# Turning both normalised activations with VectorE block transposes and SBUF-to-SBUF DMAs, and running the down projection one step later

## Chip, cores and metric

The kernel runs on 1 core of one Trainium2 chip. The metric is device time in microseconds (us), the median of three runs. The engines are TensorE (PE, its weight loads PEld), VectorE (DVE), ScalarE (ACT), GpSimd (POOL) and SyncE (SP), which issues most of the DMAs. Each engine runs its own list of instructions in order and waits on semaphores.

## The reference, cut

```
for each of 8 batches, x is [512 tokens, 256]; W = 128
x = x + attn(layernorm(x)) ; x = x + ffn(layernorm(x))      # no affine part in the norms

attn: q, k, v = split(x @ w_attn.T); q = q / W; blocks of 128 tokens
      each block sees its own keys and those of the block before
      sim = q @ k.T, 0 outside the causal window; a = relu(sim) ** 2
      out = (a @ v) @ w_o.T
ffn:  ternary weights round(w / mean|w|) clipped to -1..1
      hidden = sigmoid(x @ w1.T) * (x @ w2.T)                # 704 wide
      out = hidden @ w3.T
```

## The kernel before, in words

All eight batches lie in SBUF (`xs`). The products with w_attn are folded beforehand: `m_hi`, `m_lo` are q's and k's weights multiplied, `wvo` v's and w_o's. Matmul operands are in a 32-bit format that rounds, so each is kept as a rounded high part (a copy on ACT) and a low part, the difference (DVE for what comes from PSUM, POOL for the hidden values). A batch of attention is: the normalised x (`xn1`, tokens on partitions) turned to `xT_hi`, `xT_lo` (channels on partitions); z = M x (`z_products`); u = x W (`u_products`); `scores`; mask; squares; `attend`, whose result DVE adds to `xs` (`add_attention`) while it takes the statistics of the second norm. Then `xn2`, turned to `x2T_hi`, `x2T_lo`, feeds the ffn: `up(f, n)` for n = 0 to 5 (five chunks of 128 hidden channels, n = 5 a tail of 64), `gates` (sigmoid on ACT), `hidden` (the product on DVE), `hid_high` on ACT, `hid_low` on POOL, `down(f, n)`.

`turn` makes the turned tiles: eight 128x128 transposes on TensorE for each norm's output, four of them into one PSUM bank.

The eight PSUM banks are two `a_bank` (every stage of the attention and the turns, in rotation: `a_take` waits on `a_drained` until the last content of the bank has been read), four `up_bank`, two `d_bank` for the down projection.

A step is written out by hand on each engine. `step(a, f)` with f = a - 1 runs the attention of batch a between the ffn chunks of batch f. Step 1 (`begun`) stands apart, since the third ternary weight is made ready within it; steps 2 to 6 are a loop; step 7 looks no batch ahead. The last ffn follows alone. In the step before, `down(f, 0)` to `down(f, 5)` stand at the end, and around them the turns of batch a + 1's x and batch a's x2.

What sets the order are these waits: `up(f, n)` waits for `hidden(f, n-2)`, which frees its bank; `gates(f, n)` for `up(f, n)`; `hidden(f, n)` for `gates(f, n)` and for `hid_low(f, n-2)`; `scores` half h for z's low parts and, through `a_take`, for the u low part of half h; SP stores batch b when both halves of `add_ffn(b)` are done.

Of the kernel before, what the change touches and what calls it, by code (L numbers as in the profile page):

```python
# [38 lines left out]
A_USES = 12  # L39


# [5 lines left out]
def turn_of(b, stage, last):  # L47

    if isinstance(b, int) and (b, stage) in FIRST_TURNS:
        return FIRST_TURNS[b, stage]  # L50
    if stage == XT:
        return b * A_USES - 2
    if stage == X2T:
        return b * A_USES + (10 if isinstance(b, int) and b == last else 12)
    return b * A_USES + 2 + 2 * stage


def highs_of(b, stage, last):

    if isinstance(b, int) and (b, stage) in FIRST_HIGHS:  # L60
        return FIRST_HIGHS[b, stage]
    if stage == XT:
        return b * 8 - 2
    if stage == X2T:
        return b * 8 + (6 if isinstance(b, int) and b == last else 8)
    return b * 8 + 2 + 2 * stage


def build(nc, x, w_attn, w_o, w1, w2, w3, out):
# [16 lines left out]
    with ExitStack() as ctx:  # L86
# [37 lines left out]
        xn1, xn2 = sb("xn1", [P, NB, D]), sb("xn2", [P, NB, D])  # L124
        xT_hi, xT_lo = sb("xT_hi", [P, KD, T], F32R), sb("xT_lo", [P, KD, T], F32R)
# [42 lines left out]
        stored = sem("stored")  # L168
        waits_alone = sem("waits_alone")
# [48 lines left out]

        def xblk(b, j, n=1):

            return xs[:, bass.ds(b * XB + j * D, n * D)]
# [3 lines left out]
        def _(sp):  # L225
# [16 lines left out]
            with sp.Fori(0, B - 1) as i:  # L242

                sp.wait_ge(out_ready, 2 * i + 2)
                dst = out_dram[:, bass.ds(i, 1)].rearrange("p o j d -> p (o j) d")
                src = xs[:, bass.ds(i * XB, XB)].rearrange("p (j d) -> p j d", j=NB)
                sp.dma_start(dst, src).then_inc(stored, 16)

# [8 lines left out]
        def _(pe):  # L257
# [40 lines left out]
            def z_products(b):  # L298

                x_hi, x_lo = xT_of(b)  # L300
                for m in range(KD):
                    bk = a_take(b, ZT, m, need=XT)
# [45 lines left out]
            def up(b, n):  # L348
# [4 lines left out]
                if n == 0:  # L353

                    pe.wait_ge(a_drained, turn_of(b, X2T, B - 1) + 2)
# [104 lines left out]
            def step(a, f, ahead, begun=False):  # L460

                if not begun:
                    z_products(a)
                up(f, 0)
                if not begun:
                    u_products(a)
                if begun:

                    pe.wait_ge(ternary_ready, 6)
                    pe.wait_ge(below3_ready, 2)  # L470
                    turn_ternary((len(FILLS12), len(FILLS12) + 1))
                up(f, 1)
                if begun:
                    turn_ternary((len(FILLS12) + 2,))
                up(f, 2)
                scores(a)
                up(f, 3)
                up(f, 4)
                attend(a)
                if begun:  # L480

                    pe.wait_ge(prep_drained, N_FILLS)
                down(f, 0)
                up(f, 5)
                if ahead:
                    turn(a + 1, XT, xn1, xn1_ready)
                down(f, 1)
                down(f, 2)
                down(f, 3)

                if ahead:
                    down(f, 4, (0,))
                    turn(a, X2T, xn2, xn2_ready, (0,))
                    down(f, 4, (1, 2))
                    turn(a, X2T, xn2, xn2_ready, (1,))
                    down(f, 4, (3,))
                else:
                    turn(a, X2T, xn2, xn2_ready)
                    down(f, 4)
                down(f, 5)  # L500

            step(1, 0, True, begun=True)
            with pe.Fori(2, B - 1) as i:
                step(i, i - 1, True)
            step(B - 1, B - 2, False)
            last = B - 1
            for n in range(NU):
# [10 lines left out]
        def _(act):  # L518
# [9 lines left out]
            def z_high(b):  # L528
                high_pair(b, ZT, lambda m: z_hi[:, m, :])
# [92 lines left out]
            def step(a, f, ahead, begun=False):  # L622
                if not begun:
                    z_high(a)
                gates(f, 0)
                if not begun:
                    u_high(a, (0,))
                hid_high(f, 0)
                if not begun:
                    u_high(a, (1,))  # L630
                if begun:
                    drain_ternary((len(FILLS12), len(FILLS12) + 1))
                for n in (1, 2):
                    gates(f, n)
                    hid_high(f, n)
                    if begun and n == 1:
                        drain_ternary((len(FILLS12) + 2,))
                squares(a, 0)
                squares(a, 1)
# [4 lines left out]
                if ahead:  # L644
                    x_high(a + 1)
                hid_high(f, 5)
                tail_stack(f)
                x2_high(a)

            step(1, 0, True, begun=True)  # L650
            with act.Fori(2, B - 1) as i:
                step(i, i - 1, True)
            step(B - 1, B - 2, False)
            last = B - 1
            for n in range(NU - 1):
# [10 lines left out]
        def _(dve):  # L666
# [22 lines left out]
            def x_low(b):  # L689
                for k in range(KD):  # L690
                    low(b, XT, k, xT_of(b)[0][:, k, :], xT_of(b)[1][:, k, :])

# [116 lines left out]
            def step(a, f, ahead, begun=False):  # L809
                if not begun:  # L810
                    z_low(a)
                hidden(f, 0)
# [4 lines left out]
                if not begun:  # L817
                    u_low(a)
                hidden(f, 1)
                if ahead:  # L820
                    normalise(a + 1, mv1, rstd1, rstd1_ready, a + 3, xn1, xn1_ready)
                hidden(f, 2)
                mask(a, 0)
                mask(a, 1)
                hidden(f, 3)
                hidden(f, 4)
                add_attention(a)
                normalise(a, mv2, rstd2, rstd2_ready, a * 2 + 1, xn2, xn2_ready, (0, 1))
                hidden(f, 5)
                normalise(a, mv2, rstd2, rstd2_ready, a * 2 + 2, xn2, xn2_ready, (2, 3))  # L830
                if ahead:
                    x_low(a + 1)
                x2_low(a)
                add_ffn(f)

            step(1, 0, True, begun=True)
            with dve.Fori(2, B - 1) as i:
                step(i, i - 1, True)
            step(B - 1, B - 2, False)
            last = B - 1  # L840
            for n in range(NU):
# [10 lines left out]
        def _(pool):  # L852
# [66 lines left out]
            def step(a, f, ahead):  # L919
                hid_low(f, 0)  # L920
                if ahead:
                    inv_std1(a + 1)
                hid_low(f, 1)
                hid_low(f, 2)
                at_low(a)
                hid_low(f, 3)
                hid_low(f, 4)
                inv_std2(a)
                hid_low(f, 5)

            step(1, 0, True)
            with pool.Fori(2, B - 1) as i:
                step(i, i - 1, True)
# [26 lines left out]
```

## Time and profile before

| | |
|---|---|
| median of three runs | 250.73 us (250.66 to 250.84) |
| profiled execution, span | 249.0 us |
| TensorE busy | 241.9 us, 97% |
| VectorE busy | 169.3 us, 68% |
| ScalarE busy | 126.8 us, 51% |
| GpSimd busy | 117.1 us, 47% |

The span runs from the first to the last instruction of one profiled execution; the median is 1.7 us above it and also covers what lies around the span. Busy times overlap. Matmuls are pipelined, so the pace of TensorE is read from start to start and not from a record's duration; the same holds, to a smaller degree, on DVE and ACT.

### The profile page before, as it was taken

Reading aid. Unit: us, or ns where it says so; the run is one execution under the profiler, and the core shown is the slowest. Engines: PE = TensorE matmul, PEld = TensorE weight load, DVE = VectorE, ACT = ScalarE, POOL = GpSimd, SP = SyncE. Lnnn points to the kernel's source line nnn. Section 1 sums busy time; section 2 is a strip of 40 time slices with the busy share of each in tenths; the row PEclk is TensorE's granted clock in tenths of the full one; section 3 lists DMA queues with packets and bytes.
Section 4 is the critical chain, followed back from the end, with each engine's and each line's share of the span. In section 5 each row is a group of like instructions: output and inputs, shape, how many; then the busy total and the mean of one; then the engine's idle time right before and its main releaser. Section 6 shows DMA issues by size and latency. Waiting matters only on the chain.

```text
span 249.0 us, 4807 instructions
## 1 busy us (share of the span) xinstructions
PE 241.9 (97%) x1594; PEld 217.8 (87%) x1594; DVE 169.3 (68%) x376; ACT 126.8 (51%) x226; POOL 117.1 (47%) x132
## 2 busy tenths in 40 slices
PE   7899989999999999999999999999999999999994
PEld 6789877899888988899888988899888998899884
DVE  3689997677684966777684966767684974457353
ACT  2576476645437534645446534546356444644460
POOL 2622794673067704574067613475057622565250
PEclk9999999999999999999999999999999999999999
DMA  7963450000200010000200001000200002000202
GB/s 224 345 200 106 149 170 1 1 3 1 84 3 0 1 65 21 0 0 0 84 0 0 0 33 51 0 0 0 84 0 0 0 3 81 0 3 0 84 3 84
DMA packets 11307, 11.75 MB, mean 47 GB/s; under 512 B 416, under 2 KB 11040, under 8 KB 11296
## 3 DMA queue, kind: packets, MB, share of 16 engines
q1 hardware_dynamic: 10480, 10.81, 13.5%
q10 hardware_dynamic: 816, 0.79, 0.9%
q8 instruction: 7, 0.11, 0.2%
q14 instruction: 4, 0.03, 0.0%
HBM read 7.41 MB, written 4.19 MB: 47 GB/s over the span
## 4 chain that ended last, share of the span: by engine, by line
PE 89%; DVE 4%; DMA 2%; ACT 1%; issue 1%; POOL 1%; SPq 0%; POOLq 0%
PE up L364 33%; PE a_bank L294 33%; PE d_bank L387 16%; PE a_bank L285 4%; DMA wat<-in_L_attn_w_attn_dram 2%; PE d_bank L410 2%; DVE z_lo L687 1%; DVE above L778 1%; DVE below L778 1%; ACT x2T_hi L523 1%; POOL rstd L859 1%; DVE x2T_lo L687 1%; ACT w12T L576 0%; PE up L285 0%; PE d_bank L402 0%
## 5 line engine op out<-in xcount | busy, mean ns | idle before, releaser
L874 POOL TENSOR_TENSOR hid_lo<-hid,hid_hi 128x512 fp32r<-128x512 f32 x39 | 50.9, 1305 | 95.0 <-ACT hid_hi L562 95.0
L364 PE MATMUL up<-x2T_hi,w12T 128*128 128x512 f32 x176 | 69.7, 396 | 0.8 <-ACT w12T L576 0.6
L364 PE MATMUL up<-x2T_lo,w12T 128*128 128x512 f32 x176 | 69.6, 396 | 0.0
L739 DVE TENSOR_TENSOR hid<-up,gate 128x512 f32<-128x512 f32 (+1 forms) x48 | 33.0, 687 | 45.7 <-ACT gate L553 45.4
L562 ACT ACTIVATE hid_hi<-hid 128x512 fp32r<-128x512 f32 x40 | 25.2, 630 | 31.5 <-DVE hid L739 31.5
L387 PE MATMUL d_bank<-w3T,hid_hi 128*128 128x256 f32 x160 | 40.7, 291 | 0.0
L364 PEld LDWEIGHTS up<-x2T_hi,w12T 128*128 128x128 f32 x176 | 33.1, 188 | 8.0 <-ACT w12T L576 0.8
L364 PEld LDWEIGHTS up<-x2T_lo,w12T 128*128 128x128 f32 x176 | 33.0, 188 | 7.0
L387 PE MATMUL d_bank<-w3T,hid_lo 128*128 128x256 f32 x160 | 39.1, 281 | 0.0
L553 ACT ACTIVATE gate<-up 128x512 f32<-128x512 f32 x40 | 23.5, 587 | 19.7 <-PE up L364 19.6
L681 DVE TENSOR_SCALAR xn<-xs,mv,rstd 128x256 f32 (+1 forms) x64 | 29.2, 507 | 2.1 <-POOL rstd L859 1.3
L387 PEld LDWEIGHTS d_bank<-w3T,hid_hi 128*128 128x128 f32 x160 | 30.2, 189 | 0.1
L387 PEld LDWEIGHTS d_bank<-w3T,hid_lo 128*128 128x128 f32 x160 | 30.2, 189 | 0.1
L669 DVE BATCH_NORM_STATS2 stats<-xs 128x6 f32 (+1 forms) x64 | 23.3, 415 | 4.2 <-DMA xs<-in_L_attn_x_dram 3.0
L881 POOL TENSOR_TENSOR at_lo<-sc_sq,at_hi 128x512 fp32r<-128x512 f32 (+1 forms) x16 | 19.3, 1227 | 8.2 <-ACT at_hi L545 8.1
L859 POOL TENSOR_TENSOR rstd<-veps,neg_half 128x2 f32<-128x2 f32 (+1 forms) x25 | 20.6, 824 | 2.1
L523 ACT ACTIVATE z_hi<-a_bank 128x512 fp32r<-128x512 f32 x16 | 9.6, 597 | 16.1 <-PE a_bank L294 16.1
L687 DVE TENSOR_TENSOR x2T_lo<-a_bank,x2T_hi 128x512 fp32r<-128x512 f32 x16 | 10.9, 690 | 9.3 <-ACT x2T_hi L523 9.3
L294 PE MATMUL a_bank<-u_hi,at_hi 128*128 128x256 f32 x56 | 16.0, 286 | 0.4 <-DVE z_lo L687 0.4
L294 PE MATMUL a_bank<-wvo_hi,xT_hi 128*128 128x256 f32 x56 | 15.8, 283 | 0.0
L294 PE MATMUL a_bank<-z_hi,xT_hi 128*128 128x256 f32 x56 | 15.8, 283 | 0.0
L294 PE MATMUL a_bank<-z_hi,xT_lo 128*128 128x256 f32 x56 | 15.8, 282 | 0.0
(126 smaller groups left out, 513.9 us busy)
## 6 DMA issues: line engine op xcount, KB each, us to landing
xs<-in_L_attn_x_dram SPq DMA_DIRECT2D x7, 512.0 KB, 4.2
out_dram<-xs SPq DMA_DIRECT2D x7, 512.0 KB, 2.9
w_n<-in_L_ffn_w_dram SPq DMA_DIRECT2D x2, 640.0 KB, 5.9
w_n<-in_L_ffn_w_dram SPq DMA_DIRECT2D x1, 704.0 KB, 8.1
wat<-in_L_attn_w_attn_dram SPq DMA_DIRECT2D x1, 512.0 KB, 5.7
out_dram<-xs SPq DMA_DIRECT2D x2, 256.0 KB, 2.2
xs<-in_L_attn_x_dram ACTq DMA_DIRECT2D x1, 256.0 KB, 3.6
xs<-in_L_attn_x_dram SPq DMA_DIRECT2D x1, 256.0 KB, 3.2
```

Of the source, the lines that this page charges most:

```text
L294: last = pe.matmul(out_ap, l, r, start=(at == 0), stop=(at == n - 1))
L364: last = pe.matmul(up_bank[n % 2][g][:, :], w12T[:, k, c, :], part[:, k, :], start=(at == 0), stop=(at == 2 * KD - 1))
L387: last = pe.matmul(d_bank[j // 2][:, (j % 2) * D:(j % 2 + 1) * D], part, w3T[:, n, :], start=(n == 0 and j % 2 == 0 and q == 0), stop=(n = ...
L553: g = act.activation(gate[:, n % 2, :], up_bank[n % 2][0][:, :], ACT.Sigmoid)
L562: act.activation(hid_hi[:, n, :], hid[:, n % 2, :], ACT.Copy).then_inc(hid_hi_ready, 1)
L669: dve.bn_stats(stats[:, j, :], xblk(b, j)).then_inc(stats_done, 1)
L681: dve.tensor_scalar(xn[:, j, :], xblk(b, j), mv[:, j, 0:1], rstd[:, j:j + 1], ALU.subtract, ALU.mult).then_inc(xn_ready, 1)
L687: dve.tensor_tensor(dst, bank_of(b, stage, h)[:, :], hi.bitcast(F32), ALU.subtract).then_inc(a_drained, 1)
L739: dve.tensor_tensor(hid[rows, n % 2, :], up_bank[n % 2][1 if n < HC else 0][rows, :], gate[rows, n % 2, :], ALU.mult).then_inc(hid_ready, 1)
L859: pool.tensor_tensor(rstd[:, blocks], veps[:, blocks], neg_half[:, blocks], ALU.pow).then_inc(rstd_ready, 1)
L874: pool.tensor_tensor(o, i, h.bitcast(F32), ALU.subtract).then_inc(hid_lo_ready, 1)
L881: pool.tensor_tensor(at_lo[:, h, cols], sc_sq[:, h, cols], at_hi[:, h, cols].bitcast(F32), ALU.subtract).then_inc(at_lo_ready, 1)
```

## The change

Batches 0 and 1 of the first norm, and batches 0 and 7 of the second, keep the transposes on TensorE. For the others:

- DVE turns the whole of `xn` (128 partitions by 1024) in blocks of 32x32 by one instruction (`turn1`, `turn2`), which reads with a stride of four elements and writes `turned1` or `turned2`.
- SP issues four SBUF-to-SBUF DMAs (`spread`): each takes the 32 partitions of one quarter of `turned` and lays four runs of 256 elements of each on 128 partitions of the raw tile (`xT_raw`, which lies in the room of `wat`, or `x2T_raw`).
- ACT copies the raw tile to the high part (`x_high_landed`, `x2_high_landed`), in place of the PSUM bank; POOL makes x's low part (`x_low_landed`), DVE x2's (`x2_low_landed`).

The first `step(a)` in the diff is TensorE's. The step is written anew on all engines: `step(a)` runs the attention of batch a, the ups of f = a - 1 and the downs of g = a - 2. The downs stand between z, u and scores; the ups stand after them in two runs of three with `attend` between. The first step runs no down; two halves of a down stand behind step 7, around the turn of batch 7.

```diff
+            def turn_blocks(dst, src):
+                return dve.transpose(dst[:, :].rearrange("p (m g r) -> p m g r", m=4, r=32),
+                                     src[:, :, :].rearrange("p j (k c m) -> p m (j k) c", c=32, m=4))
+            def spread(raw, turned, landed):
+                for q in range(4):
+                    sp.dma_start(raw[:, q * D:(q + 1) * D],
+                                 turned[32 * q:32 * q + 32, :].rearrange("c (m e) -> c m e", e=D)).then_inc(landed, 16)
...
+            spread1(2)
+            spread2(1)
+            spread1(3)
+            store(0)
+            with sp.Fori(1, B - 3) as i:
+                spread2(i + 1)
+                spread1(i + 3)
+                store(i)
...
+            def x_high_landed(b):
+                act.wait_ge(xT_landed, (b - 1) * 64)
+                for k in range(KD):
+                    act.activation(in_order(xT_hi, k), landed_as(xT_raw, k), ACT.Copy).then_inc(x_hi_ready, 1)
...
+            def step(a):
+                f, g = a - 1, a - 2
+                z_products(a)
+                down(g, 0)
+                down(g, 1)
+                u_products(a)
+                down(g, 2)
+                down(g, 3)
                 scores(a)
+                down(g, 4)
+                down(g, 5)
+                for n in (0, 1, 2):
+                    up(f, n)
+                attend(a)
+                for n in (3, 4, 5):
+                    up(f, n)
...
+            last = B - 1
+            for n in (0, 1, 2):
+                down(last - 1, n)
+            turn(last, X2T, xn2, xn2_ready)
+            for n in (3, 4, 5):
+                down(last - 1, n)
```

On POOL the step is now: `hid_low(g,5)`, the inverse root of norm 1, `at_low(a)`, then `hid_low(f,0)`, x's first low part, `hid_low(f,1)`, x's second low part, `hid_low(f,2)`, the two inverse roots of norm 2, `hid_low(f,3)` and `hid_low(f,4)`.

DVE, the end of a step. Before, `hid` is the product of a chunk, `xs<-a_bank,xs` the addition of the attention, `stats` and `mv` the statistics of the second norm:

```order
L739 TENSOR_TENSOR hid<-up_1,gate 128x512 x2
L722 TENSOR_TENSOR xs<-a_bank,xs 128x512
L669 BN_STATS stats<-xs 128x6 x2
L722 TENSOR_TENSOR xs<-a_bank,xs 128x512
L675 BN_AGGR mv<-stats 128x2 x2
L669 BN_STATS stats<-xs 128x6 x2
L675 BN_AGGR mv<-stats 128x2 x2
L681 TENSOR_SCALAR xn<-xs,mv,rstd 128x256 x2
L739 TENSOR_TENSOR hid<-up_0,gate 64x512
L681 TENSOR_SCALAR xn<-xs,mv,rstd 128x256 x2
```

The same place in the changed kernel:

```order
L834 TENSOR_TENSOR hid<-up_1,gate 128x512 x3
L817 TENSOR_TENSOR xs<-a_bank,xs 128x512
L736 BN_STATS stats<-xs 128x6 x2
L817 TENSOR_TENSOR xs<-a_bank,xs 128x512
L742 BN_AGGR mv<-stats 128x2 x2
L736 BN_STATS stats<-xs 128x6 x2
L742 BN_AGGR mv<-stats 128x2 x2
L834 TENSOR_TENSOR hid<-up_1,gate 128x512
L748 TENSOR_SCALAR xn<-xs,mv,rstd 128x256 x4
L762 STREAM_TRANSPOSE turned<-xn 128x1024
L834 TENSOR_TENSOR hid<-up_1,gate 128x512
L834 TENSOR_TENSOR hid<-up_0,gate 64x512
```

Chunk 3 moved behind the addition, chunk 4 behind the norm and the turn.

ACT, the ffn part of a step. Before, from the second pair of squares on:

```order
L545 ACTIVATE at_hi<-sc_pos 128x384
L553 ACTIVATE gate<-up_0 128x512
L562 ACTIVATE hid_hi<-hid 128x512
L553 ACTIVATE gate<-up_0 128x512
L562 ACTIVATE hid_hi<-hid 128x512
L556 ACTIVATE gate<-up_0 64x512
L523 ACTIVATE xT_hi<-a_bank 128x512 x2
L564 ACTIVATE tail_hi<-hid 64x512
L568 ACTIVATE tail_st<-hid 64x512
```

In the changed kernel, from there on (`wat` is the room of the raw x tile):

```order
L599 ACTIVATE at_hi<-sc_pos 128x384
L607 ACTIVATE gate<-up_0 128x512
L616 ACTIVATE hid_hi<-hid 128x512
L574 ACTIVATE xT_hi<-wat 128x512 x2
L607 ACTIVATE gate<-up_0 128x512
L616 ACTIVATE hid_hi<-hid 128x512
```

x's high part moved from behind gate 5 to a place between the first chunk and gate 1, and it waits there for the DMAs. The tail's two copies moved into the next step, between the two copies of z.

DVE, the front of a step in the changed kernel:

```order
L754 TENSOR_TENSOR z_lo<-a_bank,z_hi 128x512 x2
L736 BN_STATS stats<-xs 128x6 x4
L742 BN_AGGR mv<-stats 128x2 x4
L754 TENSOR_TENSOR u_lo<-a_bank,u_hi 128x512
L748 TENSOR_SCALAR xn<-xs,mv,rstd 128x256 x4
L754 TENSOR_TENSOR u_lo<-a_bank,u_hi 128x512
L785 TENSOR_TENSOR x2T_lo<-x2T_raw,x2T_hi 128x512 x2
L810 SCALAR_TENSOR_TENSOR sc_pos<-a_bank,cap 128x512
L810 SCALAR_TENSOR_TENSOR sc_pos<-a_bank,cap 128x384
L762 STREAM_TRANSPOSE turned<-xn 128x1024
```

The normalisation now stands between the two halves of u's low part, which were next to each other before.

## Rows read from the trace of the kernel before

**Rows 1.** The page: span, busy times, granted clock, chain by engine, one costly group.

```profile
span 249.0 us, 4807 instructions
...
PE 241.9 (97%) x1594; PEld 217.8 (87%) x1594; DVE 169.3 (68%) x376; ACT 126.8 (51%) x226; POOL 117.1 (47%) x132
...
PEclk9999999999999999999999999999999999999999
...
PE 89%; DVE 4%; DMA 2%; ACT 1%; issue 1%; POOL 1%; SPq 0%; POOLq 0%
...
L881 POOL TENSOR_TENSOR at_lo<-sc_sq,at_hi 128x512 fp32r<-128x512 f32 (+1 forms) x16 | 19.3, 1227 | 8.2 <-ACT at_hi L545 8.1
```

**Rows 2.** The chain in order of time: start us, us, what (x matmuls).

```profile
36.47 2.13 PE up L364 x8
...
60.98 2.86 PE a_bank L294 x12
...
202.40 2.86 PE a_bank L294 x12
...
209.95 3.73 PE up L364 x16
213.69 2.87 PE a_bank L294 x24
```

**Rows 3.** Timeline of TensorE around a group of transposes: start us, us, what.

```profile
139.66 1.03 PE L285 MATMUL a_bank<-ident,xn 128*128 128x128 f32 x8
...
140.66 0.28 PE L387 MATMUL d_bank<-w3T,hid_lo 128*128 128x256 f32 x1
```

**Rows 4.** Timeline of DVE in the same step; the releaser of idle time in brackets.

```profile
123.71 1.40 DVE L669 BATCH_NORM_STATS2 stats<-xs 128x6 f32 x4
125.26 0.38 DVE L675 BATCH_NORM_AGGREGATE mv<-stats 128x2 f32<-128x6 f32 x4 [0.15 <-DVE stats L669]
...
128.34 2.35 DVE L681 TENSOR_SCALAR xn<-xs,mv,rstd 128x256 f32 x4
...
136.38 0.69 DVE L739 TENSOR_TENSOR hid<-up,gate 128x512 f32<-128x512 f32 x1 [1.18 <-ACT gate L553]
136.99 0.68 DVE L722 TENSOR_TENSOR xs<-a_bank,xs 128x512 f32 x1
...
140.22 0.25 DVE L675 BATCH_NORM_AGGREGATE mv<-stats 128x2 f32<-128x6 f32 x2
...
141.93 0.73 DVE L681 TENSOR_SCALAR xn<-xs,mv,rstd 128x256 f32 x2
142.58 1.28 DVE L687 TENSOR_TENSOR xT_lo<-a_bank,xT_hi 128x512 fp32r<-128x512 f32 x2
```

**Rows 5.** Timeline of ACT in the same step.

```profile
135.23 0.63 ACT L562 ACTIVATE hid_hi<-hid 128x512 fp32r<-128x512 f32 x1 [0.76 <-DVE hid L739]
135.77 0.58 ACT L553 ACTIVATE gate<-up 128x512 f32<-128x512 f32 x1
137.11 0.63 ACT L562 ACTIVATE hid_hi<-hid 128x512 fp32r<-128x512 f32 x1 [0.76 <-DVE hid L739]
...
141.95 0.63 ACT L564 ACTIVATE tail_hi<-hid 64x512 fp32r<-64x512 f32 x1 [0.38 <-DVE hid L739]
142.61 0.63 ACT L568 ACTIVATE tail_st<-hid 64x512 fp32r<-64x512 f32 x1
```

**Rows 6.** Timeline of POOL in the same step.

```profile
126.50 1.04 POOL L859 TENSOR_TENSOR rstd<-veps,neg_half 128x4 f32<-128x4 f32 x1
129.16 1.38 POOL L874 TENSOR_TENSOR hid_lo<-hid,hid_hi 128x512 fp32r<-128x512 f32 x1 [1.63 <-ACT hid_hi L562]
```

**Rows 7.** DMA issues of the page: count, KB each, us from issue to landing.

```profile
xs<-in_L_attn_x_dram SPq DMA_DIRECT2D x7, 512.0 KB, 4.2
...
out_dram<-xs SPq DMA_DIRECT2D x2, 256.0 KB, 2.2
```

**Rows 8.** Timeline of SP's issues at the start.

```profile
1.28 0.46 SPq L228 DMA_DIRECT2D wat<-in_L_attn_w_attn_dram  x1
```

More of the change, by code:

```diff
@@ L458, in _, with first_step @@
             turn_ternary(range(3, len(FILLS12)))
[L460 to L475, printed above, removed]
+            def first_step():
+                up(0, 0)
+                scores(1)
+                up(0, 1)
+                pe.wait_ge(ternary_ready, 6)
+                pe.wait_ge(below3_ready, 2)
+                turn_ternary((len(FILLS12), len(FILLS12) + 1))
+                up(0, 2)
+                turn_ternary((len(FILLS12) + 2,))
+                attend(1)
+                for n in (3, 4, 5):
+                    up(0, n)
+                pe.wait_ge(prep_drained, N_FILLS)
@@ L500, in step @@
[L500 to L505, printed above, removed]
-            last = B - 1
+                for n in (3, 4, 5):
+                    up(f, n)
+            first_step()
+            step(2)
+            with pe.Fori(3, B - 1) as i:
+                step(i)
+            step(B - 1)
+            last = B - 1
+            for n in (0, 1, 2):
+                down(last - 1, n)
@@ L643, in step @@
                 gates(f, 5)
[L644 to L653, printed above, removed]
+            first_step()
+            step(2, True)
+            with act.Fori(3, B - 1) as i:
+                step(i, True)
+            step(B - 1, False)
             last = B - 1
+            hid_high(last - 1, 5)
+            tail_stack(last - 1)
+            x2_high(last)
             for n in range(NU - 1):
@@ L807, in _, with norm2, first_step, step @@
             compare(above3[:, :, H:H3], w3_n[:, :, HC * P:H], thr, 2, ALU.is_gt)
[L809 to L812, printed above, removed]
+            def norm2(a):
+                normalise(a, mv2, rstd2, rstd2_ready, a * 2 + 1, xn2, xn2_ready, (0, 1))
+                normalise(a, mv2, rstd2, rstd2_ready, a * 2 + 2, xn2, xn2_ready, (2, 3))
+            def first_step():
+                hidden(0, 0)
+                mask(1, 0)
+                mask(1, 1)
+                wait_alone(dve, x_loaded, 48)
+                block_stats(2, stats1, stats1_done)
+                moments(2, stats1, stats1_done, mv1, mv1_ready)
+                hidden(0, 1)
+                normalise(2, mv1, rstd1, rstd1_ready, 4, xn1, xn1_ready)
+                turn1(2)
+                hidden(0, 2)
+                add_attention(1)
+                hidden(0, 3)
+                norm2(1)
+                turn2(1)
+                hidden(0, 4)
+                hidden(0, 5)
+            def step(a, ahead):
+                f, g = a - 1, a - 2
+                z_low(a)
                 if ahead:
```

216 lines of the change are left out of this document (136 added, 80 removed).

## The prediction, on record before the result

> **What bounds the kernel now.** First the page: TensorE is busy 97% of the span, the next engine 68%, and the chain that ended last is 89% TensorE [rows 1]. Then the chain in order of time: a middle step runs from one z product to the next, and five of them take 202.40 - 60.98 = 141.4 us, 28.28 us each [rows 2]. Inside a step I found no gap on TensorE. So a microsecond of matmul saved is one saved as long as the other engines keep up, and DVE and ScalarE (ACT) have 32% and 49% of idle time, which is slack only if it lies where the new order needs it. The sum is made against the span of 249.0 us; the median 250.73 lies 1.7 above it, and I add differences to the median.
>
> **What it removes.** Eight transposes push the next matmul back by 140.66 - 139.66 = 1.00 us, where a plain matmul takes 0.12 (2.87/24), so eight cost 0.88 [rows 2, 3]. Twelve such groups go (x of batches 2 to 7, x2 of batches 1 to 6): 12 x 0.88 = **10.6 us** of TensorE. A step's matmuls are then 28.28 - 1.76 = 26.5 us. The other matmuls are only moved.
>
> **What it adds, off TensorE.** Per step two DVE block turns of 1024 elements, four DMAs for each, two ACT copies and two low parts from SBUF in place of PSUM; x's low parts move to POOL. No block turn is in the trace. From a subtraction of 512 elements at 0.69 us and a pair of 256-wide normalisations at 0.65 [rows 4], a fixed part near 0.15 and 1 ns an element give 1.25 us (the next instruction 1.15 after its start). Bounds: 1.0 and, at half rate, 2.4. For the four DMAs: an issue on SP takes 0.46 us and a hop, 0.48, the smallest quiet transfer of 256 KB lands 2.2 us after its issue, a 512 KB load 4.2 [rows 7, 8]. So turn to landing is 3 x 0.48 + 2.2 and two hops of 0.1, about **3.9 us**; bounds 3.4 and 6.0 (3 x 0.6 + 4.2).
>
> **Where the new order closes a ring.** Every engine runs in its own order, so I follow one step from the start of `hidden(f,3)` to that of the next batch, with these hops, start to start: hid to hid_hi 0.73 [rows 4, 5], hid_hi to the next gate 0.54, gate to hid 0.61.
> - `hidden(f,3)` now stands behind all of `add_attention`, and `hidden(f,4)` behind `norm2` and `turn2`. The second pair of norms starts 1.5 after `hidden(f,3)` (1.71 from the aggregates [rows 4], which now start 0.23 before it), 0.65, turn 1.15, then hid 4, hid_hi, gate 5, hid 5 (1.88): 5.2.
> - ACT must do the tail's high part, its stack (0.66) and its own 0.63 before the second z_hi; z_lo is 0.6 later: 0.73 + 0.66 + 0.63 + 0.6 takes it to 7.8 [rows 5].
> - DVE: z_lo 0.61, statistics 1.55; aggregates to norm 1.97 (the 1.71 of a pair plus 0.26, an estimate for the wider power, 1.04 long [rows 4, 6]): 11.9. Normalise, two pairs: 13.2. Only then the second u_lo, 0.75 with its hop: 14.0. The second half of the scores waits for it, since it takes the bank.
> - TensorE: half the scores 1.43, down 4 and 5 with 12 x 0.12, up 0 with half of 3.73 [rows 2]: 18.7. Then 0.27 to the gate (a matmul's record outlives its issue pace by 0.16, plus a hop), 0.71 to hid (0.61 and an idle engine's 0.1), 0.73 and 0.54: at 20.95 ACT reaches `x_high_landed`.
> - Two copies 1.08, gate 1, hid 1, hid_hi 1, gate 2, hid 2 (0.61 + 0.73 + 0.54 + 0.61): 24.5. Then 0.61, and `add_attention` 3.48 (136.99 to 140.22 and 0.25 [rows 4]): **28.6**. `up(f,5)` waits for that `hidden(f,3)`.
>
> So the ring takes 28.6 us even if no DMA is waited for: longer than the 26.5 of the matmuls, and longer than a step takes now. With the DMAs: the second mask starts 0.25 after the scores end at 15.4, turn1 at 16.2, it ends at 17.45, x has landed at 21.35, 0.4 after ACT wants it. Behind that wait stand gates 1 to 5 on ACT, for them hidden on DVE, for that the ups. A step is **29.0 us**, 2.5 of stall, at the second u half, the second scores half and above all up 5. turn2's DMAs have until the second u_hi, some 3 us of slack over 3.9, and cost nothing; the stores and the load loop on SP stand behind or ahead of the spreads at no cost while that holds.
>
> A page states a rule that speaks against the turn: the Trainium skill, SBUF — State Buffer (Door 1: The DMA port swizzle), says that reads in which each access crosses into a new 16-byte line pay a penalty, for fp32 from a stride of four elements. The block turn reads xn with just that stride. No row here shows such a read; what it would do is the third case below.
>
> **The first step.** up 0 of batch 0 ends at 38.6 [rows 2]. Then: scores to 41.5; up 1, the ternary groups, up 2 and attend follow on TensorE. The second mask runs 41.7 to 42.3, the statistics to 43.85; ACT's squares of that mask end at 43.5, POOL's second `at_low` (a little over 1.0, the row's mean being 1.23 with the wider half [rows 1]) at 44.7, the inverse root, which stands behind it, at 46.0. From 46.0 DVE normalises batch 2, and POOL's `hid_low` runs beside it; in the loop that makes four norms last 2.35 instead of 1.3 [rows 4, 6]. So turn1 runs from 48.3 to 49.5, x lands at 53.4, two copies and gate 3 follow, `hidden(0,3)` starts at 55.1. up 5 needs its end (0.7) and takes 0.9, z of batch 2 starts at 56.9 as the chain counts, against 54.0 without waits (60.98 less 5.2 of down and 1.76): **2.9 us** of stall. The low parts on POOL stand behind `inv_std2` and may hold z until 57.7, but step 2's ring begins at 55.1 and does not feel it.
>
> The longer norms agree with the Trainium skill, SBUF — State Buffer (Who interferes with whom): a VectorE instruction in a two-port mode and a GpSimd instruction exclude each other for their whole length. By it the x2 low parts, now with two SBUF inputs, could wait for POOL too; POOL is idle where they stand.
>
> **The last steps.** Step 7 has no norm, turn1 or x_high ahead. It keeps the late z_lo: 0.8. The x2 of batch 7 stays on TensorE, with down 3 to 5 as cover; its low part is 0.2 later than now.
>
> **Sum.** 2.9 + 5 x 2.5 + 0.8 + 0.2 = 16.4 us of new stall, against 10.6 of matmuls gone: +5.8, 250.7 + 5.8 = **256.5 us**.
>
> **Rivals.**
> 1. TensorE stays the bound. For it: 97% busy now, and DVE idle for a third of the span. 250.7 - 10.6 = 240.1. Against it: the ring. The result is faster than before only if the ring is below (10.6 - 3.9)/5 + 26.5 = 27.8 us, so 0.8 less than my 28.6 with no DMA wait at all. 25 hops of some 0.05 too much would do half of that. 13%, and most of that nearer 248 than 240.
> 2. The ring as summed: 62%, between 252 and 263.
> 3. The turn runs at half rate, 2.4 us, by strided reads. turn2 adds 1.15 to the ring, and x lands at 16.2 + 1.15 + 2.4 + 3.9 = 23.65, 1.55 after ACT wants it: 31.3 us a step, stalls 4.1 + 24 + 1 = 29: 269. 10%.
> 4. The DMAs take 6.0 from turn to landing: 31.1 us a step, 5.0 + 23 + 1: 269. The sources are 32 partitions each, which no transfer in the trace has. Points between (5.0 gives 263) are as likely as the end. 8%.
> 5. Gain and stall cancel, within 0.5 of now: 7%, 3 of it inside 0.2%.
>
> **How the numbers follow.** The likeliest case gives 256.5. Taking both ends of the unknown costs, and leaving out 1 in 10 on each side, the range is 247.5 to 268. About 0.2%, 0.5 us, is what can be told from no change. Faster 0.13, same 0.03, slower 0.84.
>
> **What would show it.** Right: TensorE's busy time falls by about 10 us while the span grows; step length (z to z) 29; DVE waits at hid for ACT gate, and ACT at xT_hi for a DMA of half a us per step; TensorE's largest waits are up 5 for hid and the second scores for u_lo. Turn about 1.25 us; from its end to xT_hi 3.9. Wrong: steps of 26.5 with no wait on TensorE (case 1), turns over 2 us (3), or ACT waiting over 2 us for xT (4). It would also fail if the granted clock, full in every slice now [rows 1], fell in the stalls.

## The result, and the profile after

The changed kernel takes 282.36 us in the median (280.85 to 283.21, four runs), the kernel before 250.75 in the same comparison: ratio 1.123 [1.117, 1.129]. It is slower, as forecast, but by 31.6 us and not by 5.8, and it lies above the forecast's range (247.5 to 268). The profiled execution has a span of 280.5 us, 31.5 above that of before. Executions of one kernel can lie up to 2 us apart (most of the kernel before at 250.3 to 251.2, some at 252.1 to 252.6), so differences are judged by the intervals of the ratios.

The page of the changed kernel, against [rows 1] and [rows 7]: span, TensorE's busy time, the granted clock in 40 slices, the chain by engine, three groups (busy, mean ns, idle before and releaser) and the new DMAs (count, KB each, us to landing).

```profile
span 280.5 us, 4570 instructions
...
PE 244.3 (87%) x1498; PEld 213.2 (76%) x1498; DVE 188.3 (67%) x376; ACT 126.4 (45%) x226; POOL 130.3 (46%) x144
...
PEclk9999999959999979999999899999799999999999
...
DVE 24%; issue 23%; PE 18%; POOL 17%; ACT 9%; DMA 4%; SPq 1%; DVEq 1%; POOLq 1%; ACTq 0%
...
L407 PE MATMUL up<-x2T_hi,w12T 128*128 128x512 f32 x176 | 71.8, 408 | 18.1 <-DVE hid L834 17.0
...
L748 DVE TENSOR_SCALAR xn<-xs,mv,rstd 128x256 f32<-128x256 f32 (+1 forms) x64 | 32.3, 558 | 7.3 <-POOL rstd L980 6.9
...
L762 DVE STREAM_TRANSPOSE turned<-xn 128x1024 f32<-128x1024 f32 x12 | 24.6, 2051 | 1.4 <-DVE xn L748 1.0
...
wat<-turned SPq DMA_DIRECT2D x24, 128.0 KB, 2.7
```

No engine is the bound any more: TensorE's share of the chain fell from 89% to 18%, and the chain now runs round all engines. This is what a closed ring looks like on the page. Three entries already speak against the working: a block turn takes 2.05 us and not 1.25, the normalisations' mean is 558 ns (507 on the page of before), and five slices of the clock stand at 8 or below. TensorE's busy time did not fall by the 10 us of the 96 transposes that are gone (1594 records to 1498) but rose by 2.4. A matmul right behind a wait has a longer record, and so has every matmul at a lower clock (0.79 and 0.63 us in the rows on the clock below, for 0.40); how the difference divides between the two was not separated.

The waits of the changed kernel: who waited for whom, us in total, times, the longest.

```profile
PE up L407 <- DVE hid L834: 17.0, 11, 4.4
...
ACT xT_hi L574 <- DMA wat<-turned: 14.0, 6, 3.4
...
PE a_bank L331 <- DVE z_lo L754: 10.7, 11, 2.4
```

One turn of the ring on DVE, in the order of [rows 4]: start us, us, what, idle time before it and what ended it.

```profile
157.41 0.69 DVE L834 TENSOR_TENSOR hid<-up,gate 128x512 f32<-128x512 f32 x1
158.02 2.57 DVE L748 TENSOR_SCALAR xn<-xs,mv,rstd 128x256 f32 x4
160.74 2.03 DVE L762 STREAM_TRANSPOSE turned<-xn 128x1024 f32<-128x1024 f32 x1
162.68 0.67 DVE L834 TENSOR_TENSOR hid<-up,gate 128x512 f32<-128x512 f32 x1
164.66 0.68 DVE L834 TENSOR_TENSOR hid<-up,gate 64x512 f32<-64x512 f32 x1 [1.32 <-ACT gate L610]
...
167.32 0.69 DVE L754 TENSOR_TENSOR z_lo<-a_bank,z_hi 128x512 fp32r<-128x512 f32 x1 [1.34 <-ACT z_hi L565]
...
171.44 1.38 DVE L748 TENSOR_SCALAR xn<-xs,mv,rstd 128x256 f32 x4 [1.02 <-POOL rstd L980]
...
175.68 2.05 DVE L762 STREAM_TRANSPOSE turned<-xn 128x1024 f32<-128x1024 f32 x1
...
184.27 0.69 DVE L834 TENSOR_TENSOR hid<-up,gate 128x512 f32<-128x512 f32 x1 [4.30 <-ACT gate L607]
...
190.18 0.69 DVE L834 TENSOR_TENSOR hid<-up,gate 128x512 f32<-128x512 f32 x1
```

The same stretch on ACT, where x's high part waits for the last DMA:

```profile
182.50 1.16 ACT L574 ACTIVATE xT_hi<-wat 128x512 fp32r<-128x512 f32 x2 [1.87 <-DMA wat<-turned]
```

On SP, whose queue issues the four DMAs:

```profile
177.75 2.50 SPq L255 DMA_DIRECT2D wat<-turned  x4
```

And on POOL, beside the second norm:

```profile
158.85 1.27 POOL L995 TENSOR_TENSOR hid_lo<-hid,hid_hi 128x512 fp32r<-128x512 f32 x1
```

Laid beside the forecast ring, segment by segment (start to start, us):

| segment | forecast | trace | difference |
|---|---|---|---|
| hidden(f,3) to turn2 | 2.15 | 3.33 | +1.18 |
| turn2 to hidden(f,4) | 1.15 | 1.94 | +0.79 |
| to hidden(f,5) | 1.9 | 1.98 | +0.1 |
| to the second z_lo | 2.6 | 2.66 | +0.06 |
| to norm 1 of the next x | 4.1 | 4.12 | 0 |
| to turn1 | 4.3 | 4.24 | -0.06 |
| turn1 to xT_hi | 5.15 | 6.82 | +1.67 |
| xT_hi to hidden(f,3) | 7.65 | 7.68 | 0 |
| sum | 29.0 | 32.77 | +3.8 |

Three segments hold nearly all of the error. Of turn1's 1.67, 0.80 is the turn itself; 0.87 lies between its end and the copy (177.73 to 182.50, 4.77 us for the forecast's 3.9). The SP row tells why: four issues take 2.50 us, 0.63 from one to the next where the working had 0.48, and the last lands 2.7 later.

The step itself, from z product to z product, is (225.22 - 59.30)/5 = 33.18 us in this trace, the five between 32.4 and 33.6, and 28.29 before. The two rows of TensorE's timeline that bound those five steps:

```profile
59.30 0.63 PE L331 MATMUL a_bank<-xT_hi,m_hi 128*128 128x512 f32 x1
...
225.22 0.39 PE L331 MATMUL a_bank<-xT_hi,m_hi 128*128 128x512 f32 x1
```

### The profile page after: what moved, and what is told of

Read it like the earlier page. It is cut to its first block, busy times and chain, and to the rows that moved or that the text cites. A ratio compares the mean times of both kernels' runs of the same rounds, so it can differ in the third digit from the quotient of the medians.

```text
span 280.5 us, 4570 instructions
## 1 busy us (share of the span) xinstructions
PE 244.3 (87%) x1498; PEld 213.2 (76%) x1498; DVE 188.3 (67%) x376; ACT 126.4 (45%) x226; POOL 130.3 (46%) x144
## 4 chain that ended last, share of the span: by engine, by line
DVE 24%; issue 23%; PE 18%; POOL 17%; ACT 9%; DMA 4%; SPq 1%; DVEq 1%; POOLq 1%; ACTq 0%
DVE xn L748 8%; PE up L407 7%; PE a_bank L331 6%; POOL rstd L980 5%; POOL hid_lo L995 5%; DVE hid L834 4%; POOL xT_lo L1043 3%; POOL at_lo L1002 3%; PE d_bank L430 3%; DMA wat<-turned 2%; DVE stats L736 2%; DMA wat<-in_L_attn_w_attn_dram 2%; DVE x2T_lo L785 2%; DVE turned L762 2%; ACT tail_st L622 2%
## 5 line engine op out<-in xcount | busy, mean ns | idle before, releaser
L407 PE MATMUL up<-x2T_hi,w12T 128*128 128x512 f32 x176 | 71.8, 408 | 18.1 <-DVE hid L834 17.0
L834 DVE TENSOR_TENSOR hid<-up,gate 128x512 f32<-128x512 f32 (+1 forms) x48 | 32.8, 684 | 53.9 <-ACT gate L607 44.3
L430 PE MATMUL d_bank<-w3T,hid_hi 128*128 128x256 f32 x160 | 38.9, 281 | 0.0
L748 DVE TENSOR_SCALAR xn<-xs,mv,rstd 128x256 f32<-128x256 f32 (+1 forms) x64 | 32.3, 558 | 7.3 <-POOL rstd L980 6.9
L430 PEld LDWEIGHTS d_bank<-w3T,hid_hi 128*128 128x128 f32 x160 | 30.2, 189 | 0.4
L331 PE MATMUL a_bank<-wvo_hi,xT_hi 128*128 128x256 f32 x56 | 18.4, 328 | 10.3 <-DVE z_lo L754 10.3
L736 DVE BATCH_NORM_STATS2 stats<-xs 128x6 f32<-128x256 f32 (+1 forms) x64 | 23.3, 415 | 4.3 <-DMA xs<-in_L_attn_x_dram 3.1
L762 DVE STREAM_TRANSPOSE turned<-xn 128x1024 f32<-128x1024 f32 x12 | 24.6, 2051 | 1.4 <-DVE xn L748 1.0
L331 PEld LDWEIGHTS a_bank<-wvo_hi,xT_hi 128*128 128x128 f32 x56 | 11.9, 213 | 12.3 <-DVE z_lo L754 12.1
L598 ACT ACTIVATE sc_sq<-sc_pos 128x512 f32<-128x512 f32 (+1 forms) x16 | 9.2, 574 | 22.3 <-DVE sc_pos L810 21.9
L1043 POOL TENSOR_TENSOR xT_lo<-wat,xT_hi 128x512 fp32r<-128x512 f32 x12 | 15.3, 1283 | 8.0 <-ACT xT_hi L574 8.0
L565 ACT ACTIVATE u_hi<-a_bank 128x512 fp32r<-128x512 f32 x16 | 9.6, 598 | 17.7 <-PE a_bank L331 17.7
```

The source lines that it names most:

```text
L331: last = pe.matmul(out_ap, l, r, start=(at == 0), stop=(at == n - 1))
L407: last = pe.matmul(up_bank[n % 2][g][:, :], w12T[:, k, c, :], part[:, k, :], start=(at == 0), stop=(at == 2 * KD - 1))
L430: last = pe.matmul(d_bank[j // 2][:, (j % 2) * D:(j % 2 + 1) * D], part, w3T[:, n, :], start=(n == 0 and j % 2 == 0 and q == 0), stop=(n = ...
L736: dve.bn_stats(stats[:, j, :], xblk(b, j)).then_inc(stats_done, 1)
L748: dve.tensor_scalar(xn[:, j, :], xblk(b, j), mv[:, j, 0:1], rstd[:, j:j + 1], ALU.subtract, ALU.mult).then_inc(xn_ready, 1)
L762: return dve.transpose(dst[:, :].rearrange("p (m g r) -> p m g r", m=4, r=32), src[:, :, :].rearrange("p j (k c m) -> p m (j k) c", c=32, ...
```

## The experiments

Each is compared with the kernel before, and the ratios have 95% intervals. "z to z" is the mean of the five middle steps, taken as above. A ratio compares all executions of the same rounds, so it can differ a little from the quotient of the medians shown.

| kernel | us | ratio | z to z |
|---|---|---|---|
| before | 250.75 | 1 | 28.29 |
| changed | 282.36 | 1.123 [1.117, 1.129] | 33.18 |
| changed, no DMAs | 269.46 | 1.075 [1.070, 1.080] | 30.70 |
| changed, turn reads unit stride | 270.66 | 1.081 [1.075, 1.087] | 31.33 |
| changed, x copies later | 277.91 | 1.109 [1.104, 1.115] | 31.81 |
| changed, x low parts narrow | 280.80 | 1.122 [1.115, 1.128] | 32.77 |
| new order alone | 255.68 | 1.019 [1.014, 1.025] | 28.80 |
| new order, chunk 3's low part narrow | 250.70 | 0.998 [0.995, 1.000] | 28.20 |
| changed, two repairs | 267.32 | 1.063 [1.058, 1.067] | 30.66 |
| old order, x alone turned | 250.97 | 1.001 [0.998, 1.004] | 28.34 |
| the same, permuted norm | 251.77 | 1.004 [1.000, 1.007] | 28.42 |
| x alone turned, tail on DVE | 248.83 | 0.990 [0.986, 0.994] | 27.84 |
| both | 248.30 | 0.991 [0.988, 0.994] | 27.91 |

### What the DMAs cost

```diff
-                for q in range(4):
-                    sp.dma_start(raw[:, q * D:(q + 1) * D], ...).then_inc(landed, 16)
+                sp.sem_inc(landed, 64)
```

> Left out: the four SBUF-to-SBUF DMAs of both turns; SP raises the landed semaphores by itself as soon as a turn is done, so the raw tiles hold other data. Everything else as in the changed kernel. Theory (a ring of hand-ordered instructions, 32.8 us a step in the trace, in which ScalarE waits for x's DMAs at 182.50 although it could have gone on at 180.54): each of five steps gets 2.0 us shorter, the first step 3.1: 282.4 - 13 = 269.5 us, steps of 30.8. Rival (the DMAs are the whole trouble): steps of 26.5 and about 245. Rival (TensorE's stalls and its lower clock feed themselves): hardly a change in the rest of the step, but the clock back at full and 260 or less.

Measured 269.46 us, 12.9 less than the changed kernel and as the ring gave, and turn2 of two late steps starts 31.04 apart (151.53 and 182.57). So the DMAs are worth 12.9 us together, and the ring is still 2.8 us longer than a step of before without them.

### What the stride of the turn costs

```diff
-   src[:, :, :].rearrange("p j (k c m) -> p m (j k) c", c=32, m=4)
+   src[:, :, :].rearrange("p j (k m c) -> p m (j k) c", c=32, m=4)
```

> Changed in what it computes: the block turns read xn with a stride of one element in place of four, so the elements land elsewhere. Same number of elements, same DMAs. If the stride of 16 bytes makes the turn last 2.05 us, it falls to about 1.25, turn2 and turn1 each take 0.8 off the ring, and the time is 282.4 - 5 x 1.6 - 0.8 = 273.6 us. If the turn costs some 2 ns an element whatever the stride, nothing changes: 282.4.

The turns of this kernel, grouped:

```profile
L762 DVE STREAM_TRANSPOSE turned<-xn 128x1024 f32<-128x1024 f32 x12 | 14.9, 1240 | 1.4 <-DVE xn L748 1.0
```

1.24 us where the stride of four elements made it 2.05, and 270.66 us: 11.7 less. Five steps give 5 x (33.18 - 31.33) = 9.3 of it, the first step 1.5 (its z product stands at 57.78 for 59.30), the end the rest. The expectation, 273.6, was 2.9 too high: it took 1.6 us from a step, and the mean step lost 1.85. The steps that this change leaves are 31.2 to 31.6 us long. The size first expected for a turn, 1.25, was right for a turn that reads neighbours.

### Moving the x copies out of the ring's way

```diff
 (ACT)
-                    if ahead and n == 0:
+                    if ahead and n == 2:
 (POOL)
-                    if ahead and n < KD:
-                        x_low_landed(a + 1, n)
+                if ahead:
+                    for k in range(KD):
+                        x_low_landed(a + 1, k)
```

> Same result as the changed kernel. ScalarE copies the landed x behind the high part of chunk 2 in place of chunk 0, and GpSimd's two low parts move behind hid_low(f,2). Ring theory: the wait for the DMAs (2.0) and the two copies (1.1) leave the ring, but GpSimd's two low parts now stand ahead of the inverse roots of norm 2 and give some 1.5 back: steps of 31.0 to 31.5, 274 us. If only engine totals mattered: no change.

277.91 us: 4.5 less, not the 8 expected. ACT's wait for the DMAs is gone but for the first one (3.0 us), and DVE's waits for POOL's inverse roots rose from 6.9 to 15.6 us. Most of the gain is in the first of the five steps (29.59); the last three are 31.8 to 32.9, and the part behind the last z product is 2.4 us longer than in the changed kernel. POOL in one step of this kernel:

```profile
150.14 2.56 POOL L1043 TENSOR_TENSOR xT_lo<-wat,xT_hi 128x512 fp32r<-128x512 f32 x2
```

And DVE:

```profile
153.73 0.74 DVE L748 TENSOR_SCALAR xn<-xs,mv,rstd 128x256 f32 x2 [1.49 <-POOL rstd L980]
154.75 1.71 DVE L748 TENSOR_SCALAR xn<-xs,mv,rstd 128x256 f32 x2 [0.28 <-POOL rstd L980]
```

The two low parts now stand directly ahead of the inverse root of norm 2, and DVE waits 1.5 us for it. The work was moved out of one queue's critical place into another's.

### What lengthens the second norm

norm2 takes 2.57 to 2.60 us in steps 2 to 6 of the changed kernel (3.00 in step 1), norm1 1.38. First suspect: x's low parts on POOL, made 16 elements wide instead of 512.

```diff
-   pool.tensor_tensor(in_order(xT_lo, k), landed_as(xT_raw, k), ...)
+   pool.tensor_tensor(in_order(xT_lo, k)[:, :, :, 0:1], landed_as(xT_raw, k)[:, :, :, 0:1], ...)
```

> Left out: 31 of 32 columns of x's low parts on GpSimd (the instructions stay, 16 elements wide in place of 512). Ring theory: the second norm stands in the ring, and lasts 3.3 us from hidden(f,3) to the turn in place of 2.15 because GpSimd's rstd and hid_low are late and share the port with it; with 2.4 us less on GpSimd ahead of them the step loses about 1.0 to 1.2: 276 to 277 us. If GpSimd has no part in it: 282.4.

A miss: 280.80 us, within 2 us of the changed kernel, and the norm of steps 2 to 6 is as long as ever (2.58 to 2.60). These low parts are not what holds it.

Then the new order alone: no DMAs, as in the first of these runs, and a turn of one block of 32x32 (0.2 us).

```diff
-                return dve.transpose(dst[:, :].rearrange("p (m g r) -> p m g r", m=4, r=32), ...)
+                return dve.transpose(dst[:, 0:32], src[:, 0, 0:32])
```

> Left out: the DMAs, as in the run without them, and all of both block turns but one block of 32x32. What is left is the new order of the step with turning that costs nothing on any engine: TensorE has no transposes, DVE no turns. Rival (the turning and its DMAs make the loss, the order is sound): 240 to 242 us. Ring theory: the order alone closes a ring of 29.2 us a step (31.0 without the DMAs, less 1.85 for turn2; turn1 is then off the ring), above the 28.3 of before: 269.5 - 5 x 1.85 - 1.9 = 258.3 us.

255.68 us. With turning as good as free and all twelve groups of transposes gone, the new order is still slower than the kernel before, by 1.4% at the least. Its step late in the run is 29.1 us; the forecast ring without DMAs and with a turn of 0.2 would have been 27.6, and 28.8 with the norm at its measured length. The expectation had the step (29.2), but its 258.3 us came out 2.6 too high, mostly because the first of the five steps takes 27.32.

The second suspect is POOL's low part of chunk 3, which in the changed kernel starts 0.8 us after the norm does (158.85 against 158.02 above). In this pair of runs it is the only difference:

```diff
+                if narrow:
+                    o, i, h = o[:, 0:8], i[:, 0:8], h[:, 0:8]
...
-                hid_low(f, 3)
+                hid_low(f, 3, narrow=ahead)
```

> Left out: as in the run with the order alone, and in steps 2 to 6 all but 8 columns of the low part of chunk 3 on GpSimd. In the trace the second norm lasts 2.59 us, as hid_low(f,3) starts 1.43 behind hidden(f,3), in its midst; making x's low parts narrow did not change that. If it is this instruction that holds the norm: norm 1.5, steps 1.1 shorter, 258.3 - 5.5 = 252.8 us. If the norm is slow for another reason: 258.3.

250.70 us, 5.0 less than with the full low part; 5.5 was expected. The second norm in the order alone:

```profile
140.60 2.60 DVE L746 TENSOR_SCALAR xn<-xs,mv,rstd 128x256 f32 x4
```

And with chunk 3's low part narrow:

```profile
139.70 1.54 DVE L746 TENSOR_SCALAR xn<-xs,mv,rstd 128x256 f32 x4
```

The norm is shorter by 1.06 us and the step by 1.05 (29.09 to 28.04, late steps). So a POOL subtraction of 1.3 us beside four normalisations holds them up for 1.06. The Trainium skill, SBUF — State Buffer (Who interferes with whom), states the rule that the shared port pair belongs to one of the two for its whole instruction while the other waits; the 1.06 us for a subtraction of 1.3 agree with it.

Laid in a chain, the runs account for the whole loss: 282.36 without the DMAs is 269.46 (12.9 less), without the block turns 255.68 (13.8), without chunk 3's low part beside norm2 250.70 (5.0). At the end of the chain the kernel is no faster than before, although the 10.6 us of transposes are gone: its late step is 28.04 us for 26.5 of matmuls. That remainder is the new order's own ring.

### Two repairs of the changed kernel

The norms write each output where a unit-stride turn wants it, and POOL waits with chunk 3's low part until norm2 is done.

```diff
+                    if spread:
+                        o = o.rearrange("p (k m c) -> p k c m", m=4, c=32)
+                        i = i.rearrange("p (k c m) -> p k c m", m=4, c=32)
...
+                wait_alone(pool, xn2_ready, (a + 1) * NB)
                 hid_low(f, 3)
```

> The changed kernel with two repairs and the reference's full computation: the norms write their outputs in the permuted place so that the turns read with unit stride (1.24 us for a turn instead of 2.05), and POOL waits for the second norm's outputs before it makes the low part of hidden chunk 3, so that it does not hold the norm (2.57 us, 1.54 when alone). The theory of the ring: step 32.8 - 2 x 0.8 - 1.0 = 30.2 us, and about 6 x 2.6 = 16 us less than the changed kernel: about 266 us, ratio 1.06. Rival: POOL's chunk 3, now later, is wanted by the down projection or pushes POOL's own chain (low part of chunk 4, powers) back, and the step stays at 31 or over: 270 us or more.

267.32 us, 15.0 less than the changed kernel and 1.3 above what the ring gave; it is still slower than the kernel before. Both norms of a step, and a turn:

```profile
151.27 1.84 DVE L752 TENSOR_SCALAR xn<-xs,mv,rstd 128x256 f32 x4
153.25 1.25 DVE L766 STREAM_TRANSPOSE turned<-xn 128x1024 f32<-128x1024 f32 x1
...
163.16 1.55 DVE L752 TENSOR_SCALAR xn<-xs,mv,rstd 128x256 f32 x4 [1.02 <-POOL rstd L984]
```

The permuted writes are not free: four norms take 1.55 us where they took 1.38, and 1.84 where the undisturbed ones took 1.54. That is 0.47 a step, as much as lies between the expected 30.2 and the measured 30.66. But the expectation started from a step of 32.8 and the mean was 33.18, so this agreement can be chance. Of the rival, that the later chunk 3 pushes POOL's own work back, the step shows nothing: POOL waits again before chunk 4 (1.16 us) and before the tail (0.71), and the longest waits of TensorE are still up for hid.

### Keeping the old order

If the order is at fault, turning in the old order should win. Here x alone is turned by DVE and DMAs (48 transposes fewer), in an idle stretch of DVE, and nothing else moves.

```diff
-                turn(a + 1, XT, xn1, xn1_ready)
...
                 mask(a, 1)
+                if ahead:
+                    turn1(a + 1)
...
-                    x_high(a + 1)
+                    x_high_landed(a + 1)
...
-                x_low(a + 1)
+                x_low_landed(a + 1)
```

> Same result as the reference. The kernel before, its order and its down projection in the same step; only x of batches 2 to 7 is turned by DVE blocks and four DMAs, with the turn behind the masks (DVE idles there 2.15 us before chunk 3) and both copies where the PSUM copies stood. Six groups of transposes go. If a turn of 2.05 us fits in that gap and the DMAs have landed when gate 5 is done (turn's end at 134.4 in a step, 4.8 to landing, the copies at 140.5): nothing waits, 250.7 - 6 x 0.88 = 245.4 us. If DVE or the DMAs delay it: 246 to 250.

> Same result as the reference. As the kernel with only x turned, but the normalisation writes its output with the stride, so that the block turn reads it with stride one. The turn falls from 2.05 to 1.24 us. If a strided write costs the normalisation nothing, the same time as that kernel or 0.2 less (245.2 to 245.4); if it slows the norm as it slowed the turn, DVE loses as much as it gains.

Both missed: 250.97 and 251.77 us, no gain. The step is 28.34 and 28.42. In the first of the two, TensorE's wait list has a new entry:

```profile
PE d_bank L408 <- POOL tail_st L917: 3.6, 6, 0.7
```

Its cause, on POOL's timeline and then on DVE's:

```profile
142.26 2.34 POOL L917 TENSOR_TENSOR tail_st<-hid,tail_hi 64x512 fp32r<-64x512 f32 x1 [0.77 <-ACT tail_hi L589]
```

```profile
142.18 1.29 DVE L731 TENSOR_TENSOR xT_lo<-wat,xT_hi 128x512 fp32r<-128x512 f32 x2
```

DVE's subtraction now reads both inputs from SBUF, where one came from PSUM. POOL's low part of the tail, issued 0.08 us later, takes 2.34 us and not 1.29, and the down projection's last matmuls stand behind it. In the trace of before it takes 1.29, beside the same subtractions with one input in PSUM (at 142.58, [rows 4]):

```profile
142.66 1.29 POOL L874 TENSOR_TENSOR tail_st<-hid,tail_hi 64x512 fp32r<-64x512 f32 x1 [0.77 <-ACT tail_hi L564]
```

The Trainium skill, SBUF — State Buffer (Who interferes with whom), states this too: a VectorE instruction with two SBUF inputs contends with a GpSimd instruction that reads SBUF. The 2.34 us for 1.29 agree, and by that rule the wait could have been foreseen. In the second run the turn is shortened to 1.23 and the time does not fall, so the turn's length was not what took the gain.

So the tail's low part goes to DVE in steps 1 to 6:

```diff
                 if ahead:
+                    tail_low(f)
                     x_low_landed(a + 1)
...
-                hid_low(f, 5)
+                if not ahead:
+                    hid_low(f, 5)
```

> The order of before, only x turned by the DVE block and the four DMAs (as in the run that turned x alone), and the low part of the tail's hidden values written by the DVE instead of POOL in steps 1 to 6. If what gave the saved TensorE time back there is that POOL's low part of the tail (1.29 us before, 2.34 beside the DVE's two-input subtractions for x) came late, its 0.63 us wait at the down projection's tail goes, the step falls from 28.3 to about 27.4, and the time is about 245.4 us, ratio 0.979. Rival: the extra 0.7 us of DVE work per step lies on the chain itself, or TensorE's 32 removed transposes are replaced by another wait; then about 251, ratio 1.00.

248.83 us, ratio 0.990 [0.986, 0.994]: faster than the kernel before, but by 2.0 us where 5.4 was expected, and by 0.45 a step where 0.9 was. The wait for the tail is gone. What is left of the loss, a row of TensorE's timeline at the start of a step:

```profile
145.22 0.50 PE L312 MATMUL a_bank<-xT_hi,m_hi 128*128 128x512 f32 x1 [0.20 <-DVE x2T_lo L712]
```

And of its waits:

```profile
PE a_bank L312 <- DVE x2T_lo L712: 1.1, 5, 0.3
```

The view puts 0.2 us a step on it. The end of a step shows more. The tail's last four matmuls:

```profile
144.40 0.63 PE L408 MATMUL d_bank<-w3T,tail_st 128*128 128x256 f32 x4
```

And in the trace of before, with z behind them:

```profile
145.20 0.63 PE L387 MATMUL d_bank<-w3T,tail_st 128*128 128x256 f32 x4
145.67 0.45 PE L294 MATMUL a_bank<-xT_hi,m_hi 128*128 128x512 f32 x1
```

From the tail to z it is 0.82 us here and 0.47 before; after z's first matmul another 0.05 is lost. So the wait costs 0.40, and 28.29 - 0.88 + 0.40 = 27.81, where this trace has 27.84. The price of a group of transposes, 0.88, holds. What TensorE waits for are the low parts of x2, which stand behind 1.8 us of DVE subtractions in this order (142.68 to 144.49).

> The version that turns x alone with the tail's low part on the DVE, and in addition the first norm writes its output in the permuted place so that the turn reads with unit stride (1.24 us instead of 2.06). If what is left of TensorE's waits in that version (about 0.2 us per step for x2T_lo, and DVE full around the end of a step) comes from the DVE's load, 0.8 us less of it per step takes them away: step 27.4 to 27.5 instead of 27.8, about 247 us, ratio 0.983. Rival: the turn lies in a gap of the DVE 10 us ahead of these waits and its length changes nothing there; then 248.8, ratio 0.99.

248.30 us, ratio 0.991 [0.988, 0.994], a step of 27.91 and the same wait (1.4 us in five times). The two versions cannot be told apart. That is what the rival gave: the turn is 10 us ahead of that wait and its length changes nothing there.

## Why the prediction was right, and where it failed

**Right: what bounds, and the ring.** The side of the change was right for the reason given. The matmuls saved are worth 0.88 us a group, and the new order alone, with turning free, is slower than before; with chunk 3's low part out of the way as well it is still no faster, by a ring of 28.04 us where the working, with turning free, gives 27.6. Of eight segments of the ring, five fit within 0.1 us. Of the places named for the stall, up 5 holds 13.9 of the 17.0 us that TensorE waits for hid, and ACT waits for the DMA, but 14.0 us in six times (1.8 to 2.0 in each of the last four) where half a us was named. Two others were off: the second scores half waits little for u_lo (0.39 in the step shown), and TensorE's wait for z_lo, 10.7 us in all, was not named as a large one.

**Failed: the turn at 1.25 us.** The step that failed is "a fixed part near 0.15 and 1 ns an element give 1.25 us". It holds for unit stride; the kernel reads with a stride of four elements and pays 2.05. The mechanism stood in the text as the third rival with 10%, at twice the time of each element; measured, the strided turn takes 1.65 times the other. The edit that makes the stride 1 gives back 11.7 us, more than twice what the norm below costs. The rival's condition could be read in the diff, which shows the stride, so 10% was too little. The prediction had also named a turn over 2 us as a sign of this case, and it came. The Trainium skill, SBUF — State Buffer (Door 1: The DMA port swizzle), says that each access that crosses to a new 16-byte line pays a penalty, and the slower turn agrees in kind; it goes on to call strides of fp32 free up to 4, and there the measurement decides: a stride of 4 elements took 2.05 us for 1.24. No other stride was run, so the threshold itself is not shown.

**Failed: the second norm without POOL beside it.** The prediction let POOL lengthen the norm in the first step, but in the ring it counted norm2 undisturbed: its second pair "starts 1.5 after `hidden(f,3)`", then 0.65. But in the new order POOL's chunk 3 starts beside norm2 in every step, and its row of before [rows 4, 6], four norms at 2.35 beside a POOL subtraction, was the price to take. Measured for norm2: +1.18 in the ring, 5.0 us of the time between the two runs that differ in chunk 3 alone.

**Mis-sized: turn to landing at 3.9 us.** 4.77, from issues 0.63 apart instead of 0.48 and 2.7 to landing instead of 2.2. The whole lies within the bounds of the text (3.4 and 6.0). None of it was slack any more: the late steps' wait of ACT, 1.9 us, is about the forecast 0.4 with the 0.80 of turn1 and this 0.87. At 0.87 a step it is about half of what turn1's segment was short.

**The sum, term by term.** Without waits the z product of batch 2 would have come at 60.81 - 5.2 - 1.76 = 53.85, with the prediction's 5.2 for the down projection that moved behind it.

| term | forecast | measured |
|---|---|---|
| matmuls saved | 10.6 | 12 x 0.88 = 10.6, not measured by itself; the step of the version with x alone turned agrees |
| first step's stall | 2.9 | 59.30 - 53.85 = 5.4 |
| five steps | 12.5 | 5 x (33.18 - 26.53) = 33.3 |
| from the last z product on | 1.0 | 55.28 - 46.76 - 5.2 = 3.3 |
| net | +5.8 | 42.0 - 10.6 = +31.4 (span: +31.5) |

Behind the last z product the runs without the DMAs, the turns and chunk 3's low part take 55.27, 53.58 and 52.55 us, so of that term's 3.3 the turns hold 1.7 and the low part 1.0: the second norm and the turn of batch 6 (the turn at 226.78) still stand there ahead of z's low parts, so the same two costs come once more.

The range failed with the terms: the rivals for the turn and the DMAs were each priced alone, 269 either way. The norm was in none, and no case had two of the costs high at once, though in a ring they add in every step. A slip in the first rival had no part in this: 25 hops of 0.05 make 1.25 us, more than the 0.8 that it speaks of and not half.

**The clock.** "It would also fail if the granted clock ... fell in the stalls", and it did. In the changed kernel, behind the first step's wait:

```profile
57.43 0.79 PE L407 MATMUL up<-x2T_hi,w12T 128*128 128x512 f32 x1 [4.39 <-DVE hid L834]
58.02 0.63 PE L407 MATMUL up<-x2T_lo,w12T 128*128 128x512 f32 x1
58.45 0.63 PE L407 MATMUL up<-x2T_hi,w12T 128*128 128x512 f32 x1
...
63.41 0.40 PE L331 MATMUL a_bank<-xT_lo,m_hi 128*128 128x512 f32 x1
63.64 0.40 PE L331 MATMUL a_bank<-xT_hi,m_lo 128*128 128x512 f32 x1
```

After a wait of 4.39 us the matmuls of 512 columns come 0.43 us apart, and at 63.41 0.23 again. The stretch from 56 to 64 us, with the busy time of each engine and then the granted clock:

```profile
56.00:64.00 8.00, 6.57 (x18) 5.18 (x18) 6.23 (x7) 2.64 (x6) 3.69 (x4) 0.57 0.03 5
```

The mean clock is 0.57, so most of that stretch is at the lower of the two levels, 1.2 GHz. The four matmuls that lead to z took 1.87 us there instead of 0.93, so 0.9 of the first step's extra 2.5 is the clock's; the other 1.6 stands in the turn and the landing (turn1 starts at 48.22 and the copy at 55.02, 6.80 later for the forecast's 5.15). In the later steps the lengths do not follow the clock: the step from 126.29 to 159.53 had a mean granted clock of 0.99 and took 33.24 us, the one before it and the last one had 0.95 and took 33.39 and 33.25, and the one between had 0.96 and took 32.43.

## What to carry to other kernels

Before work is moved off the bounding engine, close the ring: start at an instruction, follow each engine's own order round to its next instance, and compare that length with the step. Then price each hop as it will stand in the new order: who runs beside it on the shared port, and with what stride it reads, since a microsecond too little in a hop is lost in every step. When several uncertain costs lie on one ring, the range must hold them all at once.

A low part read from SBUF instead of PSUM is the same work in the listing and not the same on the ports. Moving x alone, with the tail's low part on DVE, is what paid here: 1.0%. Turning x2 in the old order was not tried.

## What the runs showed of the hardware

- A DVE block turn of 128 x 1024 fp32 takes 1.24 us reading neighbours and 2.05 reading every fourth element.
- Four norms that write their elements 32 apart take 1.55 us instead of 1.38.
- POOL and DVE hold each other up in both directions: four norms take 2.60 us for 1.54 beside a POOL subtraction, and a POOL subtraction 2.34 for 1.29 beside two of DVE's with both inputs in SBUF.
- Four DMAs of 128 KB from 32 partitions, issued in a row by SP, take 2.50 us to issue, and the last has landed and is read 4.77 us after the end of the turn that fed them.
- The wait shown for an instruction can be less than what it cost: 0.20 us in the row, 0.40 in the step.
- TensorE's matmuls of 512 columns came 0.43 us apart behind a wait of 4.39 us, at a mean granted clock of 0.57, and 0.23 apart some 6 us later.
